# D times x of a Mamba-2 block moved from GpSimd to TensorE, into the bank of the mix

## The chip, the cores and the metric

The kernel runs on all 8 cores of one Trainium2 chip. The metric is the device time in microseconds of the slowest core; a lower number is better. Cores 0 to 3 form one die, cores 4 to 7 the other.

## The reference, cut to what matters

Two layers run over x of shape 4 x 1024 x 256. The first is a masked cross attention (16 heads of 64) onto 77 context rows, followed by a layer norm. The second is a Mamba-2 block and then a second cross attention. The change lies in the Mamba-2 block:

```python
def _mamba2_block(x, ...):
    zxbcdt = _rms(x, norm_w) @ in_proj_w          # z 512, xBC 512+128+128, dt 8
    dt = softplus(zxbcdt[..., -8:] + dt_bias)
    xBC = silu(conv_b + causal conv of 4 taps over xBC)
    xh, Bm, Cm = split(xBC)                       # xh: 8 heads of 64
    decay = exp(dt * -exp(A_log)); dbx = dt * xh
    ys = scan(h = h*decay + dbx outer Bm; y = h . Cm)
    y = ys + D_skip[None, None, :, None] * xh     # one factor for each head
    u = _rms(y * silu(z), gnorm_w)
    return x + u @ out_proj_w
```

## The kernel before, in words

Each core owns 512 tokens of one batch row, four tiles of 128 tokens, and works through four earlier tiles as well, since the scan's state has to arrive from there. Tiles 0 to 3 are called carried: they only feed the state. Tiles 4 to 7 are full: they give output. All data are fp32.

The program is software pipelined by hand. A round i runs, on each engine, a list of steps, and a step with lag n works on tile i-n. The lists (`steps` for rounds 0 to 8, `last_steps` for rounds 9 to 12) set the order on each engine, and each engine takes its queue strictly in that order. Semaphores between the engines do the rest. DMA plays no part after the weights have come: SP's queue only brings the next x and mask and stores results.

The scan is done per tile of 128 tokens as matrix products. In the names of the code, with lines of the profile:

- TensorE: `turn_x` (L1232) transposes x's four 128x128 blocks, `decays` and `decays_between` (L1244 to L1302) give sums of the decay exponents, `inherit` (L1214) applies the old state, `mix` (L1269) makes the part of y from inside the tile, 8 heads of 128x128 by 128x64 into the PSUM bank `y_ps`, `add_state` (L1223) makes the state's increment, `turn_u` (L1290) transposes the gated y, and `project_out` (L1310) multiplies by out_proj. Between them stand the first attention (L1125 to L1142), the input projection (L1163, L1184, L1194) and the second attention (`turn_xn` L1257, `scores1` L1281, `attend1` L1142). An fp32 matmul shows as two MATMUL instructions, so `mix` shows as x16; a transpose shows as one.
- VectorE: `mix` (L835) multiplies the decay matrices by the masked scores, `from_state` (L857) moves the state's part of y out of PSUM into `inter`, `gate` adds y's two parts (L883) and multiplies by the gate (L886). `hn_norm` (L841), `xn_norm` (L779), the three convolution taps of x (L937), the softplus of dt (L902 to L925), `conv_out` (L785) and `next_state` (L863) stand in the same queue.
- ScalarE: `x_move` (L607) copies the transposed x to `x_tok`; the exponentials are L558, L634 and L639; `u_square` is L654.
- GpSimd (POOL): `x_dt` (L430) makes dt times x, `x_tail` (L467, L468) and `state_tail` (L486) scale for the state, `seg_in` (L530) lays out the decays of a tile as 128x1024, each `rstd` is a pair L439 and L441, and `conv_bc` (L517, L520) does the taps of B and C.

The two steps that the change removes are on GpSimd. `x_skip` (L435, last step of a round, lag 3) writes D times x into `y`; `skip_add` (L492, lag 4) adds `inter` to it. VectorE's `gate` then adds `y_ps`:

```python
            def gate(t):
                of_t = y[:, t - PRE, :]
                dve.wait_ge(y_done, full(t + 1))
                dve.wait_ge(inter_skip, full(t + 1))
                dve.tensor_tensor(of_t, of_t, y_ps[:, :], ALU.add).then_inc(y_sum, 1)
```

`full(n)` counts the full tiles among the first n. TensorE's list has `turn_xn` ahead of `mix` in every round, and in rounds 9 and 10 `add_state` behind it; `turn_u` of the same tile follows later in the round.

Of the kernel before, what the change touches and what calls it, by code (L numbers as in the profile page):

```python
# [13 lines left out]
ALU = mybir.AluOpType  # L14
# [51 lines left out]
for _name, _n in (("bv", J0), ("bk", J0), ("bq", J0), ("nw", KD), ("gw", JX), ("lw", KD), ("lb", KD), ("cb", JALL),  # L66
                  ("cw", JALL * TAPS)):
    COLS[_name] = slice(sum(s.stop - s.start for s in COLS.values()), sum(s.stop - s.start for s in COLS.values()) + _n)
ROWS = {}
for _name, _n in (("gamma", D), ("beta", D), ("bo", D), ("dt_bias", HM), ("A_log", HM), ("D_skip", HM), ("bounds", 2)):  # L70
    ROWS[_name] = slice(sum(s.stop - s.start for s in ROWS.values()), sum(s.stop - s.start for s in ROWS.values()) + _n)
# [88 lines left out]
def build(nc, a, out):  # L160
    ctx = ExitStack()
    with ctx:
# [3 lines left out]
        def sem(name):  # L166
            return ctx.enter_context(nc.semaphore(name))
# [36 lines left out]
        after = sb("after", [P, P])  # L204
        mhalf = sb("mhalf", [P, 1])
# [189 lines left out]
        def _(pool):  # L395
# [130 lines left out]
            def seg_in(t):  # L526
# [12 lines left out]
            steps = [(h_scale, 2), (skip_add, 4), (state_tail, 4), (halo, 2), (residual, 1), (seg_in, 3),  # L539
                     (u_scale, 4), (conv_bc, 2), (x_weight, 3), (y0_scale, 1), (x_dt, 3), (x_tail, 3), (x2_scale, 4), (x_skip, 3)]  # L540
            last_steps = [(h_scale, 2), (state_tail, 4), (skip_add, 4), (halo, 2), (seg_in, 3), (conv_bc, 2), (u_scale, 4), (x_dt, 3),
                          (x2_scale, 4), (x_tail, 3), (x_skip, 3)]
            whole_only, carried_only = {x_dt, x_skip, skip_add, seg_in, u_scale, x2_scale}, {x_tail, state_tail}
# [7 lines left out]
        def _(act):  # L551
# [197 lines left out]
        def _(dve):  # L749
# [321 lines left out]
        def _(pe):  # L1071
# [377 lines left out]
```

## Time and profile before

| what | us |
|---|---|
| median of 3 runs | 279.6 (279.31 to 282.04) |
| the profiled execution's own time | 278.38 |
| its span, slowest core (core 4) | 276.6 |
| spans of the 8 cores | 271.9 to 276.6 |
| PE busy on core 4 | 239.9 (87%) |
| DVE busy | 198.8 (72%) |
| ACT busy | 119.3 (43%) |
| POOL busy | 104.1 (38%) |

The rows that follow come from the profiled execution, on core 4. The span runs from the first instruction to the last; 1.8 us of the execution's own time lie outside it. PE is TensorE, DVE is VectorE, ACT is ScalarE, POOL is GpSimd. TensorE's clock has two levels, 1.2 and 2.4 GHz; a granted clock of 1.00 is the higher, 0.50 the lower, and numbers between are means over a stretch.

### The profile page before, as it was taken

The numbers are of one execution on the slowest core, as the hardware profiler recorded it, in microseconds if no ns is written. First come the engines' busy times: TensorE is split into PE (matmuls) and PEld (weight loads), VectorE is DVE, ScalarE is ACT, GpSimd is POOL, SyncE is SP. The second block draws the span as 40 slices with busy tenths as digits, with TensorE's granted clock in tenths as the row PEclk, the third lists the DMA queues.
The fourth block names the chain that finished last, engine by engine and source line by source line (L and its number), as shares of the span: only waits on it lengthen the run. The fifth ranks groups of instructions, "written<-read, shape, count | busy, mean of one in ns | idle before, by whom it ended". The sixth has DMA issues, their size and how long they took to land. (4 is left out here: it accounts for less than half of the span.)

```text
span 276.6 us, 3799 instructions; the slowest of 8 cores (271.9 to 276.6 us)
## 1 busy us (share of the span) xinstructions
PE 239.9 (87%) x1157; PEld 184.1 (67%) x1157; DVE 198.8 (72%) x501; ACT 119.3 (43%) x332; POOL 104.1 (38%) x172
## 2 busy tenths in 40 slices
PE   8988299988987989979889889599939989599895
PEld 6966287775946847659577477287818757467683
DVE  5488422287887959989879889884885789855651
ACT  0372021244625467555564564517333663241621
POOL 9100400102613144345344354492687545632200
PEclk9999759999996899999979979959995999779999
DMA  5889600101010010010000000000000000000000
GB/s 144 229 277 302 193 0 0 42 0 30 13 28 11 1 25 18 0 39 2 22 20 0 19 2 0 19 0 4 0 0 0 4 1 0 19 0 23 0 21 19
DMA packets 10676, 10.56 MB, mean 38 GB/s; under 512 B 1824, under 2 KB 10016, under 8 KB 10656
## 3 DMA queue, kind: packets, MB, share of 16 engines
q1 hardware_dynamic: 10368, 10.27, 12.8%
q8 instruction: 10, 0.16, 0.2%
q14 instruction: 10, 0.08, 0.1%
q10 hardware_dynamic: 288, 0.04, 0.1%
HBM read 9.79 MB, written 0.52 MB: 37 GB/s over the span
## 5 line engine op out<-in xcount | busy, mean ns | idle before, releaser
L1142 PE MATMUL ps<-vo,pT 128*128 128x256 f32 (+1 forms) x200 | 47.5, 385 | 1.0 <-ACT pT L564 1.0
L1142 PEld LDWEIGHTS ps<-vo,pT 128*128 128x128 f32 (+1 forms) x200 | 37.3, 194 | 8.4 <-issue 4.0
L1125 PE MATMUL ps<-qk,xT 128*128 128x462 f32 (+1 forms) x96 | 37.1, 508 | 0.6 <-DVE qk L986 0.6
L937 DVE SCALAR_TENSOR_TENSOR xbc<-raw,cols,xbc 128x128 f32<-128x128 f32 x96 | 36.6, 396 | 1.1 <-ACT xbc L668 1.1
L1163 PEld LDWEIGHTS ps<-hnT,w_in 128*128 128x128 f32 x180 | 26.8, 228 | 7.2 <-ACT hnT L659 5.3
L1163 PE MATMUL ps<-hnT,w_in 128*128 128x128 f32 x180 | 28.6, 318 | 1.6 <-ACT hnT L659 1.4
L439 POOL TENSOR_SCALAR st<-st 128x1 f32<-128x1 f32 x24 | 5.9, 244 | 55.6 <-ACT junk L601 31.9
L1125 PEld LDWEIGHTS ps<-qk,xT 128*128 128x128 f32 x96 | 17.9, 191 | 13.3 <-issue 11.0
L558 ACT ACTIVATE sc<-sc 128x462 f32<-128x462 f32 (+1 forms) x32 | 16.4, 526 | 23.6 <-DVE sc L762 23.1
L517 POOL TENSOR_TENSOR bc_part<-raw,cols 128x128 f32<-128x128 f32 (+1 forms) x24 | 12.3, 513 | 20.8 <-ACT xbc L668 19.6
L762 DVE TENSOR_TENSOR sc<-ps,mx 128x462 f32<-128x462 f32 (+1 forms) x32 | 17.9, 559 | 2.3
L756 DVE TENSOR_REDUCE mx<-ps 128x6 f32<-128x462 f32 (+1 forms) x32 | 17.6, 550 | 1.8 <-PE ps L1129 1.0
L668 ACT ACTIVATE xbc<-raw,cols 128x128 f32<-128x128 f32 x44 | 18.7, 484 | 0.5
L520 POOL TENSOR_TENSOR xbc<-xbc,bc_part 128x128 f32<-128x128 f32 (+1 forms) x24 | 17.6, 732 | 1.9
L524 POOL TENSOR_TENSOR xb<-xb,rv 128x256 f32<-128x256 f32 x8 | 5.8, 727 | 28.0 <-DMA xb<-in_x 28.0
L564 ACT COPY pT<-ps 128x512 f32<-128x512 f32 (+1 forms) x28 | 12.9, 490 | 7.9 <-PE ps L1135 7.7
L1135 PE MATMUL ps<-ident,sc 128*128 128x128 f32 (+1 forms) x100 | 15.3, 286 | 0.8 <-DVE vo L986 0.5
L1135 PEld LDWEIGHTS ps<-ident,sc 128*128 128x128 f32 (+1 forms) x100 | 12.3, 147 | 5.3 <-issue 2.7
L441 POOL TENSOR_TENSOR st<-st,mhalf 128x1 f32<-128x1 f32 x24 | 13.2, 551 | 2.0
L877 DVE TENSOR_TENSOR sc<-sc,sm 128x1232 f32<-128x1232 f32 x8 | 13.5, 1684 | 0.1
L805 DVE SCALAR_TENSOR_TENSOR h<-hg,st,rv 128x256 f32<-128x256 f32 x8 | 5.3, 660 | 10.0 <-POOL st L441 10.0
L868 DVE TENSOR_REDUCE sm<-sc 128x16 f32<-128x1232 f32 x8 | 11.5, 1432 | 1.4 <-ACT sc L558 1.4
(173 smaller groups left out, 487.6 us busy)
## 6 DMA issues: line engine op xcount, KB each, us to landing
w_in<-in_in_proj SPq DMA_DIRECT2D x1, 1288.0 KB, 19.7
wk<-in_Wk SPq DMA_DIRECT2D x4, 256.0 KB, 4.9
wqT<-in_WqT SPq DMA_DIRECT2D x2, 512.0 KB, 8.5
xT<-in_xT SPq DMA_DIRECT2D x8, 128.0 KB, 2.2
wv<-in_Wv SPq DMA_DIRECT2D x1, 1024.0 KB, 12.2
wo<-in_Wo SPq DMA_DIRECT2D x1, 1024.0 KB, 15.9
xb<-in_x SPq DMA_DIRECT2D x8, 128.0 KB, 2.2
w_out<-in_out_proj SPq DMA_DIRECT2D x1, 512.0 KB, 13.2
```

The source lines that it names most:

```text
L441: pool.tensor_tensor(dst, dst, mhalf[:, :], ALU.pow).then_inc(done, 1)
L520: pool.tensor_tensor(x, x, bc_part[:, 0:c - JB, :], ALU.add).then_inc(bc_tap[k], 1)
L558: return act.activation(sc[:, h0 * SK:h1 * SK], sc[:, h0 * SK:h1 * SK], ACT.Exp)
L668: e = act.activation(xbc[:, t % 3, j, :], raw[:, j, HALO:], ACT.Identity, bias=cb[:, j:j + 1], scale=cw[:, j, HALO:TAPS])
L756: dve.tensor_reduce(mx[:, h0:h1], ps[g][:, 0:(h1 - h0) * SK].rearrange("p (h k) -> p h k", k=SK), axis=AX_X, op=ALU.max).then_inc(mxs[g], 1)
L762: dve.tensor_tensor(sc[:, h0 * SK:h1 * SK].rearrange("p (h k) -> p h k", k=SK), ps[g][:, 0:(h1 - h0) * SK].rearrange("p (h k) -> p h k", k ...
L877: dve.tensor_tensor(s, s, sm0[:, :].unsqueeze(2).to_broadcast([P, H0, SK]), ALU.mult).then_inc(s0_prob, 1)
L937: i = dve.scalar_tensor_tensor(x, raw[:, j, k - 1:k - 1 + P], cw[:, j, k - 1:k], x, ALU.mult, ALU.add)
L1125: pe.matmul(ps[g][:, 0:w], xT[:, k, :], qk0[:, k, h0 * SK:h0 * SK + w], start=(k == 0), stop=False)
L1135: m = pe.transpose(dst[0:rows, i * P:(i + 1) * P], sc[:, k * P:k * P + rows], ident[:, :])
L1142: m = pe.matmul(acc, pT[0:rows, k, :], vo[0:rows, k * D:(k + 1) * D], start=(k == 0), stop=(k == len(kts) - 1))
L1163: m = pe.matmul(ps[6 + g][:, c:c + P], w_in[:, k, DI + j * P:DI + (j + 1) * P], hnT[:, k, :], start=(k == 0), stop=(k == KD - 1))
```

## The change

D times x is no longer made by GpSimd. Ahead of the loop GpSimd builds `skip`, four 128x128 matrices with D of each channel on the diagonal, from the identity and a new column block `dk` of the loaded constants. In `mix`, TensorE first multiplies x (channels on partitions, `xbc`, before its transpose) by these matrices, four fp32 matmuls of 128x128 by 128x128, with the first one opening the accumulation in `y_ps`; the eight matmuls of the mix add to it. `x_skip` and `skip_add` are gone, and `gate` adds `inter` and `y_ps` directly.

```diff
-            def x_skip(t):
-                pool.wait_ge(x_moved, t + 1)
-                pool.tensor_tensor(by_head(y[:, t - PRE, :]), by_head(x_tok), per_head(dskip), ALU.mult).then_inc(xd_ready, 1)
...
-            def skip_add(t):
-                of_t = y[:, t - PRE, :]
-                pool.wait_ge(xd_ready, full(t + 1))
-                pool.wait_ge(inter_scaled, full(t + 1))
-                pool.tensor_tensor(of_t, of_t, inter, ALU.add).then_inc(inter_skip, 1)
...
+            pool.wait_ge(ld_cols, 16)
+            for j in range(JX):
+                pool.tensor_scalar(skip[:, j, :], ident[:, :], dk[:, j:j + 1], None, ALU.mult).then_inc(skip_ready, 1)
...
             def x_move(t):
                 act.wait_ge(x_turned, t + 1)
                 act.wait_ge(dbx_ready, full(t))
-                act.wait_ge(xd_ready, full(t))
...
-                dve.wait_ge(inter_skip, full(t))
+                dve.wait_ge(y_sum, full(t))
...
             def gate(t):
                 of_t = y[:, t - PRE, :]
                 dve.wait_ge(y_done, full(t + 1))
-                dve.wait_ge(inter_skip, full(t + 1))
-                dve.tensor_tensor(of_t, of_t, y_ps[:, :], ALU.add).then_inc(y_sum, 1)
+                dve.wait_ge(inter_scaled, full(t + 1))
+                dve.tensor_tensor(of_t, inter, y_ps[:, :], ALU.add).then_inc(y_sum, 1)
...
                 pe.wait_ge(y_sum, full(t))
+                pe.wait_ge(skip_ready, JX)
+                for j in range(JX):
+                    pe.matmul(y_ps[:, j * P:(j + 1) * P], xbc[:, t % 3, j, :], skip[:, j, :], start=(j == 0), stop=False)
                 for g in (1, 0):
                     pe.wait_ge(mix_ready[g], full(t + 1))
                     for hd in range(g * HM // 2, (g + 1) * HM // 2):
                         m = pe.matmul(y_ps[:, hd * DP:(hd + 1) * DP], seg[:, t % 2, hd * P:(hd + 1) * P],
-                                      dbx[:, t % FULL, hd * DP:(hd + 1) * DP], start=True, stop=True)
+                                      dbx[:, t % FULL, hd * DP:(hd + 1) * DP], start=False, stop=(hd == HM // 2 - 1))
                 m.then_inc(y_done, 1)
```

On TensorE, at the boundary of rounds 8 and 9 (tile 5), before the change. L1214 is `inherit`, L1257 `turn_xn`, L1269 the mix, L1150 `turn_hn`, L1223 `add_state`:

```order
L1310 MATMUL ps<-w_out,uT 128x256 x4
L1302 MATMUL ps<-seg,after 128x512 x2
L1214 MATMUL ps<-state,xbc 128x512
L1257 MATMUL ps<-ident,xn 128x128 x2
L1269 MATMUL ps<-wqT,seg 128x64 x8
L1150 MATMUL ps<-ident,hn 128x128 x2
L1223 MATMUL ps<-dbxt,b_tok 128x512
```

and the same place after it, with the same steps under new line numbers (here a matmul is counted once, not twice):

```order
L1306 MATMUL ps<-w_out,uT 128x256 x4
L1298 MATMUL ps<-seg,after 128x512 x2
L1207 MATMUL ps<-state,xbc 128x512
L1250 MATMUL ps<-ident,xn 128x128 x2
L1261 MATMUL ps<-skip,xbc 128x128 x4
L1265 MATMUL ps<-wqT,seg 128x64 x8
L1143 MATMUL ps<-ident,hn 128x128 x2
L1216 MATMUL ps<-dbxt,b_tok 128x512
```

The four new matmuls stand directly ahead of the mix, behind the transposes of `turn_xn`; nothing else moves.

On GpSimd, the end of round 9 and the start of round 10 (tile 6, then `seg_in` of tile 7, L530), before. L467 and L468 are `x_tail`, L435 is `x_skip`, L486 `state_tail`, L492 `skip_add`:

```order
L430 TENSOR_TENSOR wqT<-x_tok,dt_a 128x512
L439 TENSOR_SCALAR st<-st 128x1
L441 TENSOR_TENSOR st<-st,mhalf 128x1
L467 TENSOR_TENSOR dbxt<-wqT,ecs 128x512
L468 TENSOR_TENSOR ecs<-ecs 128x8
L435 TENSOR_TENSOR wv<-x_tok,rv 128x512
L486 TENSOR_TENSOR state<-state,ecs 128x512
L492 TENSOR_TENSOR wv<-wv,inter 128x512
L530 TENSOR_TENSOR seg<-tri,dt_a 128x1024
```

and after:

```order
L431 TENSOR_TENSOR wqT<-x_tok,dt_a 128x512
L436 TENSOR_SCALAR st<-st 128x1
L438 TENSOR_TENSOR st<-st,mhalf 128x1
L464 TENSOR_TENSOR dbxt<-wqT,ecs 128x512
L465 TENSOR_TENSOR ecs<-ecs 128x8
L483 TENSOR_TENSOR state<-state,ecs 128x512
L521 TENSOR_TENSOR seg<-tri,dt_a 128x1024
```

`seg_in` now follows `state_tail` at once; before, it stood behind `skip_add`, which waits for VectorE's `from_state` of the same round.

## Rows read from the trace of the kernel before

**Rows 1.** Span and mean granted clock of the slowest core.

```profile
core 4: 276.6 us, clock 0.920
```

**Rows 2.** The chain that ended last: start, length, engine, tile, line.

```profile
235.39 1.92 POOL wv L492
...
253.08 1.28 POOL wv L492
```

**Rows 3.** Windows of 2 us, TensorE: busy (instructions), granted clock, DMA.

```profile
180.00:182.00 2.00, 1.61 (x10) 0.72 0.00 0
...
186.00:188.00 2.00, 2.00 (x7) 0.58 0.04 8
...
208.00:210.00 2.00, 2.00 (x13) 0.54 0.00 0
...
238.00:240.00 2.00, 0.24 (x1) 0.72 0.00 0
```

**Rows 4.** Timeline of tile 4, round 8 (in brackets idle before, and its releaser).

```profile
178.72 2.13 DVE L835 TENSOR_TENSOR seg<-seg,gm 128x512 f32<-128x512 f32 x2
...
180.27 1.48 POOL L435 TENSOR_TENSOR wv<-x_tok,rv 128x512 f32<-128x512 f32 x1
...
180.39 3.21 PE L1269 MATMUL ps<-wqT,seg 128*128 128x64 f32 x16 [2.07 <-DVE seg L835]
...
183.21 1.27 POOL L492 TENSOR_TENSOR wv<-wv,inter 128x512 f32<-128x512 f32 x1
183.28 1.35 DVE L841 TENSOR_SCALAR hn<-h,st 128x256 f32<-128x256 f32 x1 [0.72 <-POOL st L441]
```

**Rows 5.** Timeline: eight halves of fp32 128x128x128 matmuls, at either clock.

```profile
189.19 1.06 PE L1163 MATMUL ps<-hnT,w_in 128*128 128x128 f32 x8
...
212.68 1.91 PE L1163 MATMUL ps<-hnT,w_in 128*128 128x128 f32 x8
```

**Rows 6.** Timeline of tile 5, round 9.

```profile
206.16 1.04 POOL L435 TENSOR_TENSOR wv<-x_tok,rv 128x512 f32<-128x512 f32 x1
206.23 1.12 DVE L779 TENSOR_SCALAR xn<-x,st 128x256 f32<-128x256 f32 x1 [0.72 <-POOL st L441]
...
207.41 0.44 PE L1257 MATMUL ps<-ident,xn 128*128 128x128 f32 x2 [3.12 <-DVE xn L779]
...
212.93 0.69 DVE L863 TENSOR_TENSOR state<-state,ps 128x512 f32<-128x512 f32 x1 [2.19 <-PE ps L1223]
```

**Rows 7.** Timeline of tile 6, rounds 9 and 10.

```profile
229.75 0.40 DVE L779 TENSOR_SCALAR xn<-x,st 128x256 f32<-128x256 f32 x1
...
230.07 1.13 DVE L937 SCALAR_TENSOR_TENSOR xbc<-raw,cols,xbc 128x128 f32<-128x128 f32 x1
...
233.44 0.87 DVE L937 SCALAR_TENSOR_TENSOR xbc<-raw,cols,xbc 128x128 f32<-128x128 f32 x3
...
236.26 0.30 PE L1282 MATMUL ps<-mrow,ones 65*128 65x308 bf16 x1
237.26 1.89 POOL L530 TENSOR_TENSOR seg<-tri,dt_a 128x1024 f32<-128x1024 f32 x1
237.40 0.69 DVE L883 TENSOR_TENSOR wv<-wv,ps 128x512 f32<-128x512 f32 x1 [0.63 <-POOL wv L492]
238.12 1.58 DVE L886 TENSOR_TENSOR wv<-wv,wk 128x512 f32<-128x512 f32 x1
...
239.75 1.11 PE L1290 MATMUL ps<-ident,wv 128*128 128x128 f32 x4 [3.20 <-DVE wv L886]
...
242.62 0.60 ACT L607 COPY x_tok<-ps 128x512 f32<-128x512 f32 x1
...
245.97 1.88 PE L1302 MATMUL ps<-seg,after 128*128 128x512 f32 x4
```

**Rows 8.** Timeline of tile 7, round 11.

```profile
255.91 0.42 PEld L1290 LDWEIGHTS ps<-ident,wv 128*128 128x128 f32 x4 [0.27 <-DVE wv L886]
```

**Rows 9.** GpSimd's longest wait for x, all at the start.

```profile
POOL xb L524 <- DMA xb<-in_x: 28.0, 6, 22.0
```

More of the change, by code:

```diff
@@ L65 @@
 COLS = {}
-for _name, _n in (("bv", J0), ("bk", J0), ("bq", J0), ("nw", KD), ("gw", JX), ("lw", KD), ("lb", KD), ("cb", JALL),
+for _name, _n in (("bv", J0), ("bk", J0), ("bq", J0), ("nw", KD), ("gw", JX), ("lw", KD), ("lb", KD), ("dk", JX), ("cb", JALL),
                   ("cw", JALL * TAPS)):
@@ L69 @@
 ROWS = {}
-for _name, _n in (("gamma", D), ("beta", D), ("bo", D), ("dt_bias", HM), ("A_log", HM), ("D_skip", HM), ("bounds", 2)):
+for _name, _n in (("gamma", D), ("beta", D), ("bo", D), ("dt_bias", HM), ("A_log", HM), ("bounds", 2)):
     ROWS[_name] = slice(sum(s.stop - s.start for s in ROWS.values()), sum(s.stop - s.start for s in ROWS.values()) + _n)
@@ L177, in build @@
         rv = sb("rv", [P, ROWS["bounds"].stop])
-        gamma, beta, bo, dtb, a_neg, dskip, bounds = (
-            rv[:, ROWS[n]] for n in ("gamma", "beta", "bo", "dt_bias", "A_log", "D_skip", "bounds"))
-        bv, bk, bq, nw, gw, lw, lb, cb = (cols[:, COLS[n]] for n in ("bv", "bk", "bq", "nw", "gw", "lw", "lb", "cb"))
+        gamma, beta, bo, dtb, a_neg, bounds = (
+            rv[:, ROWS[n]] for n in ("gamma", "beta", "bo", "dt_bias", "A_log", "bounds"))
+        bv, bk, bq, nw, gw, lw, lb, dk, cb = (cols[:, COLS[n]] for n in ("bv", "bk", "bq", "nw", "gw", "lw", "lb", "dk", "cb"))
         cw = cols[:, COLS["cw"]].rearrange("p (j k) -> p j k", k=TAPS)
@@ L204, in build @@
         after = sb("after", [P, P])
+        skip = sb("skip", [P, JX, P])
         mhalf = sb("mhalf", [P, 1])
@@ L292, in build @@
             sem(n) for n in ("cs_done", "cs_exp", "total_ready", "gm_ready"))
-        dbx_ready, dbxt_ready, xd_ready = sem("dbx_ready"), sem("dbxt_ready"), sem("xd_ready")
+        dbx_ready, dbxt_ready, skip_ready = sem("dbx_ready"), sem("dbxt_ready"), sem("skip_ready")
         weight_ready = sem("weight_ready")
         y_done, inter_done, delta_done = sem("y_done"), sem("inter_done"), sem("delta_done")
-        inter_scaled, inter_skip, y_sum, yg_ready, yg_sq, yg_eps, yg_rms = (
-            sem(n) for n in ("inter_scaled", "inter_skip", "y_sum", "yg_ready", "yg_sq", "yg_eps", "yg_rms"))
+        inter_scaled, y_sum, yg_ready, yg_sq, yg_eps, yg_rms = (
+            sem(n) for n in ("inter_scaled", "y_sum", "yg_ready", "yg_sq", "yg_eps", "yg_rms"))
         state_decay, state_new, state_ready = sem("state_decay"), sem("state_new"), sem("state_ready")
@@ L538, in _ @@
             pool.wait_ge(consts, 4)
[L539 to L543, printed above, removed]
+            pool.wait_ge(ld_cols, 16)
+            for j in range(JX):
+                pool.tensor_scalar(skip[:, j, :], ident[:, :], dk[:, j:j + 1], None, ALU.mult).then_inc(skip_ready, 1)
+            steps = [(h_scale, 2), (state_tail, 4), (halo, 2), (residual, 1), (seg_in, 3),
+                     (u_scale, 4), (conv_bc, 2), (x_weight, 3), (y0_scale, 1), (x_dt, 3), (x_tail, 3), (x2_scale, 4)]
+            last_steps = [(h_scale, 2), (state_tail, 4), (halo, 2), (seg_in, 3), (conv_bc, 2), (u_scale, 4), (x_dt, 3),
+                          (x2_scale, 4), (x_tail, 3)]
+            whole_only, carried_only = {x_dt, seg_in, u_scale, x2_scale}, {x_tail, state_tail}
             run_steps(FIRST, steps, whole_only, carried_only)
@@ L1414 @@
         "cols": np.concatenate([columns(i[f"L0_xattn_{n}"]) for n in ("bv", "bk", "bq")]
-                               + [columns(i[f"L1_xattn_{n}"]) for n in ("m_norm_w", "gnorm_w", "ca_ln_w", "ca_ln_b", "conv_b")]
+                               + [columns(i[f"L1_xattn_{n}"]) for n in ("m_norm_w", "gnorm_w", "ca_ln_w", "ca_ln_b")]
+                               + [columns(np.repeat(i["L1_xattn_D_skip"], DP)), columns(i["L1_xattn_conv_b"])]
                                + [conv_w], axis=1),
@@ L1431, in of_core @@
         limit = np.float32(np.finfo(np.float32).max if half else 0.0)
-        rows = [i[f"L0_xattn_{n}"] for n in ("gamma", "beta", "bo")] + [i[f"L1_xattn_{n}"] for n in ("dt_bias", "A_log", "D_skip")]
+        rows = [i[f"L0_xattn_{n}"] for n in ("gamma", "beta", "bo")] + [i[f"L1_xattn_{n}"] for n in ("dt_bias", "A_log")]
         arrays = dict(weights)
```

## The prediction
> **What bounds the kernel now.** I read the spans first: core 4 is the slowest and the one shown, and its mean clock of 0.920 says that TensorE did not have its full clock all the time [rows 1]. Then the chain that ended last. From 203 us on it passes from engine to engine, and GpSimd's `skip_add` stands in it at tiles 6 and 7, with 1.92 and 1.28 us [rows 2]. That is the visible price of the two operations, but each engine's idle time and TensorE's clock decide what their removal is worth. The windows show that clock: it falls to its lower level, 1.2 GHz, at about 180.9, 208.1 and 238.9 us (0.72 over two us is 0.56 of them low, 0.54 nearly all) and it is back at about 187.7 after the first fall [rows 3]. Each fall comes behind an idle stretch of TensorE: 2.07 us ahead of the mix of tile 4 [rows 4], 3.12 ahead of `turn_xn` in round 9 [rows 6], 3.20 ahead of `turn_u` of tile 6 [rows 7]. A low stretch of 6.8 us (180.9 to 187.7) holds 3.4 us of full-clock work. So I walk through the four full tiles, and ask in each what ends last and whether the idle time is still there.
>
> A second thing is to be seen in the timeline: VectorE's operations on SBUF alone stretch while GpSimd runs. L779 takes 0.40 us with GpSimd quiet [rows 7] and 1.12 us beside `x_skip` [rows 6]; it ends 0.15 us after `x_skip` does. L937 took 1.13 us beside another `x_skip` and 0.29 each in a free row of three; L886 took 1.58 beside `seg_in` [rows 7], and ended 0.55 us after it. L883, of the same size but with an input in PSUM, took 0.69 beside the same `seg_in`. So which GpSimd operation lies beside which VectorE operation matters as much as their sum.
>
> **The change part by part.** The new work on TensorE is four fp32 matmuls of 128x128x128 per full tile, eight MATMUL rows. The input projection has this very shape: 1.06 us for eight at the high clock, 1.91 at the low [rows 5].
>
> Start of the program: GpSimd builds `skip` behind the scaling of w_in. Four operations on 128x128 elements; the stretch of 22.0 us in which GpSimd waits for x lies right behind them [rows 9], so even at `x_skip`'s price of 1.04 us each for 128x512 they fit five times. Cost 0. The wait for `skip_ready` is met long before the first mix. The waits that replaced `inter_skip` look one tile back or at `inter` itself, and `x_move` loses one; none can be last. L883 keeps its form, one input from SBUF and one from PSUM, 0.69.
>
> Tile 4. TensorE is free at 178.3 and waits 2.07 us for the first half of L835 [rows 4]; dt times x, the last thing that the new matmuls have to wait for, is there at 178.5. They lie in this idle time: cost 0, at 1.06 of 2.07 us, and about 1.0 us of idle time remains, in two pieces. I take it that the clock then stays up, since the idle stretch that brought the fall is halved. What follows waits for VectorE's `hn_norm`: L841 starts at 183.28, behind GpSimd's rstd, which stood behind `x_skip` (1.48 us), and takes 1.35 beside `skip_add` [rows 4]. Without `x_skip` the rstd comes 1.1 us earlier, but `state_tail`, now next, holds VectorE in its place, so I take 184.0 for the end instead of 184.63. TensorE then starts `turn_hn` at about 184.1; until now it could not before about 184.9: the mix took 3.21 us at the falling clock, to 183.6 [rows 4], and eight transposes at the low clock stand between. That is 0.8 us. From 184.9 to 187.7 it did 1.4 us of work in 2.8, that is 1.4 more. Everything to 204 us hangs on this, TensorE being busy without a gap until 202. Tile 4: -2.2. Its bounds: 0, if the clock falls nevertheless, and -3.4 - 0.6 = -4.0, if the whole low stretch came back with the earlier `hn_norm`.
>
> Tile 5. `xn_norm` loses its `x_skip`: 1.12 becomes 0.40 plus a little of the small rstd now beside it, -0.6. But here TensorE has `turn_xn` ahead of the mix in its queue and waits for `xn_norm` [rows 6], so the four matmuls can't use the 3.12 us of idle time: they come after it, on the path, since VectorE idles 2.19 us for `add_state` behind the mix (L863 from L1223). What is queued behind them is the mix, `turn_hn`, `add_state` and the projection of tile 7. The price is 1.06 if they run before the clock falls and 1.91 if after; the fall came 0.7 us after TensorE had started again, so I take the middle, 1.5. `skip_add` here ends before the mix and cost nothing. Tile 5: +0.9, bounds +0.4 and +1.3.
>
> Tile 6. The mix runs at the high clock, +1.06 us; TensorE's next wait is 3.20 us ahead of `turn_u`, and `scores1`, which ended at 236.56, moves to 237.6. Hidden. On VectorE's side `skip_add` ends last: L883 waits 0.63 for it, and L886 is held until 239.70 by `seg_in` [rows 7]. Beside L937 and the operation behind it stood first `x_skip`, then `state_tail`; now only the latter does, so one hold goes, 1.13 less 0.29, -0.84 at the point where tile 7's dt is ready. But `seg_in` of tile 7 waits for just that, and nothing stands in front of it now; it starts at 232.8, among the last three L937, and holds the last two for its 1.89 us. VectorE's row is then: last L937 at 235.5 (234.31 before), 0.35 for the output add, 0.65 for `from_state`, 0.95 for `conv_out`, 0.7 each for `next_state`, L883 and L886, which is free of `seg_in`: 239.5 instead of 239.7. Tile 6: -0.2. Idle time of TensorE: 3.2 less 1.06 less 0.2, 1.9 us, near the 2.07 after which the clock fell at tile 4; I take it that it falls here still. Bounds: +0.3, and -2.0 if nothing is held.
>
> Tile 7. The four matmuls stand on the path: mix, `scores1` and `turn_u` follow without a gap. `skip_add`'s 1.28 us no longer count, but VectorE was only 0.27 us behind TensorE [rows 8], so that is all that comes back. Tile 7: +1.06 - 0.27 = +0.8, bounds +0.3 (half hidden) and +1.9 (low clock).
>
> The sum is -2.2 + 0.9 - 0.2 + 0.8 = -0.7 us, against the execution's own 278.4 (span 276.6): 277.7. The median of the runs stands 1.2 us above that execution, so I put 278.9 against 279.6.
>
> **The rivals.**
>
> Second fall avoided. If 1.9 us of idle time at tile 6 don't bring the clock down either, the work from `turn_u` on runs at full clock. L1302 stood at 245.97; it also waits for ScalarE's copy of x (L607, done at 243.2) [rows 7], so 2.7 us come back and no more: -3.4, 276.2. For it: the number is smaller than any idle stretch that brought a fall. Against: only just, and one of eight cores where it falls sets the time.
>
> Clock falls as before (slower). The new matmuls fill 1.06 us ahead of tile 4's mix but 1 us stays idle, together with what lay before `inherit`. If the clock still goes down there, the 2.2 us stay lost and the added matmuls remain: +1.5, 281.1. The place is the 2.07 us of idle time, the price is the 2.2, and the point is whether the granted clock between 181 and 187 us stays 1.00. For it: some idle time remains; against: all the cores are so alike that a halving should carry all of them over.
>
> `seg_in` doesn't hold VectorE. If the layout of tile 7's decays started after the last L937, or only stretched it, VectorE would come to L886 2.0 us earlier than I have it, TensorE would hardly idle ahead of `turn_u`, and the clock wouldn't fall: -0.7 - 2.0 - 2.7 = -5.4, 274.2. Against: three rows of three kinds show the hold [rows 6, 7]. The Trainium skill, GPSIMD Engine Reference, section Key points, names the same cause: GpSimd shares its SBUF interfaces with VectorE, in contention with VectorE instructions that have two SBUF inputs or run in a 2-port mode. L937 is of the first kind, so by that rule this rival should not occur; the trace agrees with L937's 1.13 us.
>
> **How the numbers follow.** The forecast (one fall of three gone) has 0.45, its own range 277.8 to 280.0 from the bounds of tiles 5 and 7. The second fall avoided has 0.25, clock as before 0.18, `seg_in` harmless 0.12. A measurement of this kernel can tell about 1% from no change, 2.8 us. Faster by over 1% needs 276.8 or less: most of the second rival (0.18), nearly all of the last (0.11), and 0.01 of the rest, 0.30. Slower by over 1% needs 282.4, which is the slower rival with tiles 5 and 7 at the low clock as well, 0.08. Within 1%: 0.62. The range runs from 275.2 to 281.6 and leaves out half of the last case, a third of the slower one, and tails.
>
> **What would show it.** Right: granted clock 1.00 between 180 and 187 us, and TensorE's idle time ahead of the mix of tile 4 broken up by eight rows of about 0.12 us; L779 of round 9 near 0.5 us; L883 released by PE or by nothing; one L937 of about 2.2 us beside L521 in round 9; round 11 longer by about 1 us between `turn_xn` and `turn_u`. Wrong: a fall of the clock at tile 4, or a clock that stays up at tile 6, or `seg_in` beside an unstretched L937.

## The result, and the profile after

The changed kernel takes 275.28 us in the median of 4 runs (274.01 to 276.82), the kernel before 279.46 in runs of the same series. The ratio is 0.988 (0.984 to 0.992): 3.4 us faster. (The two medians lie 4.2 us apart; I go by the ratio.) The change run once more, beside other runs of the kernel before, gave 274.83 us and 0.986 (0.981 to 0.990). The sum said -0.7; the value measured is that of the first rival, -3.4, and lies 0.1 us inside the lower end of the whole range, 275.2. The profiled execution took 275.09 us by its own time. Its spans and clocks, to be held against core 4's 276.6 us and 0.920 [rows 1]:

```profile
core 0: 273.4 us, clock 0.925
core 1: 271.6 us, clock 0.943
...
core 6: 267.8 us, clock 0.949
```

One core alone would mislead here: core 0, the slowest and the one on the page, kept a long fall of the clock at tile 4. Cores 2 and 6 have a fall of 3.4 us there, which begins 0.7 us after the start of `inherit` and costs them nothing, and the five others have none. So I cut each core's trace at the same seven starts of instructions, and take the median of the eight cores for each stretch. "To tile 4" ends where `inherit` of tile 4 starts; tile 4 runs from there to `inherit` of tile 5, tile 5 to the first `decays_between` of round 9, 6a to `turn_u` of tile 6, 6b to `decays_between` of round 10, 7 to `turn_u` of tile 7. "From tile 4" is the sum of all from `inherit` of tile 4 to the end, taken core by core, and its median. In some executions two or four cores show a lower clock throughout: the medians in us are of all runs, the ratios leave most such runs out, and the stretches leave those cores out (in three experiments below).

| kernel (us) | to tile 4 | tile 4 | tile 5 | 6a | 6b | 7 | end | from tile 4 | ratio of the runs |
|---|---|---|---|---|---|---|---|---|---|
| before | 174.03 | 25.97 | 22.74 | 14.19 | 6.15 | 9.96 | 20.62 | 99.3 | 1 |
| after | 175.32 | 23.22 | 23.41 | 13.38 | 3.33 | 10.85 | 20.58 | 95.1 | 0.988 |
| forecast of the change | | -2.2 | +0.9 | -0.2 (6a, 6b) | | +0.8 | 0 | -0.7 | |

Tile 4 gave 2.8 us, tile 5 cost 0.7, tile 6 gave 0.8 and 2.8, tile 7 cost 0.9. In the chain that ended last no GpSimd work on D stands any more; two of its pieces are the new matmuls, of tiles 5 and 7 ([rows 2] had `skip_add` at tiles 6 and 7):

```profile
205.27 1.71 PE ps L1261 x8
...
247.79 0.89 PE ps L1261 x8
```

On core 1 tile 4 went as the sum had it, but for an earlier `hn_norm`. Timeline of TensorE, against [rows 4]:

```profile
176.76 1.10 PE L1207 MATMUL ps<-state,xbc 128*128 128x512 f32 x2 [1.56 <-ACT seg L632]
178.10 1.16 PE L1261 MATMUL ps<-skip,xbc 128*128 128x128 f32 x8 [0.25 <-POOL wqT L431]
179.84 2.00 PE L1265 MATMUL ps<-wqT,seg 128*128 128x64 f32 x16 [0.57 <-DVE seg L828]
```

The 2.07 us of idle time ahead of the mix are now 0.25 and 0.57, with the new matmuls between, and the mix takes 2.00 us where it took 3.21. VectorE's queue on core 1 shows the earlier `hn_norm`, 1.13 us long beside `state_tail`, where it had been 1.35 beside `skip_add`:

```profile
181.04 1.72 POOL L483 TENSOR_TENSOR state<-state,ecs 128x512 f32<-128x512 f32 x1
...
181.78 1.13 DVE L834 TENSOR_SCALAR hn<-h,st 128x256 f32<-128x256 f32 x1
```

The windows of the same core (busy, instructions, granted clock) show 1.00 through the stretch that [rows 3] had at 0.72 and 0.58, and the fall at tile 5 that is still there:

```profile
180.00:182.00 2.00, 2.00 (x19) 1.00 0.00 0
182.00:184.00 2.00, 1.75 (x11) 1.00 0.00 0
...
204.00:206.00 2.00, 2.00 (x13) 0.52 0.00 0
```

Core 0 at the same place: the clock fell at 175.7, ahead of the first new matmul, behind an idle stretch of 2.01 us before `inherit`. Eight rows take 2.08 us there and the mix 3.54; its tile 4 took 26.7 us, against 23.2 to 23.3 on the seven others. Cores 2, 3 and 6 had the same 2.01 us ahead of `inherit`; the clock fell on 2 and 6 and held on 3.

```profile
174.43 1.10 PE L1207 MATMUL ps<-state,xbc 128*128 128x512 f32 x2 [2.01 <-ACT seg L632]
175.78 2.08 PE L1261 MATMUL ps<-skip,xbc 128*128 128x128 f32 x8 [0.25 <-POOL wqT L431]
177.65 3.54 PE L1265 MATMUL ps<-wqT,seg 128*128 128x64 f32 x16
```

Tiles 5 to 7 on core 0, to be read against [rows 6 to 8]:

```profile
204.12 0.41 DVE L772 TENSOR_SCALAR xn<-x,st 128x256 f32<-128x256 f32 x1 [0.72 <-POOL st L438]
204.59 0.69 PE L1250 MATMUL ps<-ident,xn 128*128 128x128 f32 x2 [2.41 <-DVE xn L772]
205.07 1.91 PE L1261 MATMUL ps<-skip,xbc 128*128 128x128 f32 x8
...
212.46 0.69 DVE L856 TENSOR_TENSOR state<-state,ps 128x512 f32<-128x512 f32 x1 [3.58 <-PE ps L1216]
...
232.12 2.51 DVE L930 SCALAR_TENSOR_TENSOR xbc<-raw,cols,xbc 128x128 f32<-128x128 f32 x3
232.28 1.94 POOL L521 TENSOR_TENSOR seg<-tri,dt_a 128x1024 f32<-128x1024 f32 x1 [1.70 <-DVE dt_a L918]
...
235.54 0.96 DVE L778 SCALAR_TENSOR_TENSOR xbc<-th,xbc 128x768 f32<-128x768 f32 x1
...
237.73 0.69 DVE L879 TENSOR_TENSOR wv<-wv,wk 128x512 f32<-128x512 f32 x1
238.47 0.66 PE L1286 MATMUL ps<-ident,wv 128*128 128x128 f32 x4 [1.50 <-DVE wv L879]
...
240.88 0.60 ACT L600 COPY x_tok<-ps 128x512 f32<-128x512 f32 x1
241.80 1.88 PE L1298 MATMUL ps<-seg,after 128*128 128x512 f32 x4
...
250.45 0.69 DVE L876 TENSOR_TENSOR wv<-inter,ps 128x512 f32<-128x512 f32 x1 [1.70 <-PE ps L1265]
```

At tile 5 `xn_norm` is down to 0.41 us, but the matmuls behind it ran at the low clock, 1.91 us, and VectorE's idle time ahead of L856 grew from 2.19 to 3.58. At tile 6 the three taps lie beside `seg_in` and take 2.51 us. TensorE's idle time ahead of `turn_u` fell from 3.20 to 1.50 us, and the windows from 236 to 242 us, where [rows 3] had the third fall, read:

```profile
236.00:238.00 2.00, 0.98 (x5) 1.00 0.12 42
238.00:240.00 2.00, 1.53 (x15) 1.00 0.00 0
240.00:242.00 2.00, 2.00 (x11) 1.00 0.00 0
```

L1298 then starts 0.3 us after ScalarE's copy of x, the limit that the rival had named; in the chain it comes right behind TensorE's own `project_out` (L1306), so the copy was near and not last. Only core 5 still has a fall there, of 3.4 us, and its 6b took 4.9 us, not 3.3. At tile 7 VectorE, which had come 0.27 us late, waits 1.70 us for the mix.

### The profile page after: what moved, and what is told of

Its sections match the earlier page's. It is cut to its first block and busy times, and to the rows that moved or that the text cites. A ratio compares the mean times of both kernels' runs of the same rounds, so it can differ in the third digit from the quotient of the medians.

```text
span 273.4 us, 3855 instructions; the slowest of 8 cores (267.8 to 273.4 us)
## 1 busy us (share of the span) xinstructions
PE 241.1 (88%) x1189; PEld 187.3 (69%) x1189; DVE 198.9 (73%) x501; ACT 119.1 (44%) x332; POOL 97.6 (36%) x168
## 5 line engine op out<-in xcount | busy, mean ns | idle before, releaser
L930 DVE SCALAR_TENSOR_TENSOR xbc<-raw,cols,xbc 128x128 f32<-128x128 f32 x96 | 38.7, 418 | 1.1 <-ACT xbc L661 1.1
L1156 PEld LDWEIGHTS ps<-hnT,w_in 128*128 128x128 f32 x180 | 25.8, 222 | 6.9 <-ACT hnT L652 5.3
L1156 PE MATMUL ps<-hnT,w_in 128*128 128x128 f32 x180 | 27.6, 311 | 1.7 <-ACT hnT L652 1.4
L552 ACT ACTIVATE sc<-sc 128x462 f32<-128x462 f32 (+1 forms) x32 | 16.4, 526 | 23.8 <-DVE sc L755 23.4
L511 POOL TENSOR_TENSOR xbc<-xbc,bc_part 128x128 f32<-128x128 f32 (+1 forms) x24 | 18.6, 777 | 1.9
L870 DVE TENSOR_TENSOR sc<-sc,sm 128x1232 f32<-128x1232 f32 x8 | 13.4, 1670 | 0.1
## 6 DMA issues: line engine op xcount, KB each, us to landing
wv<-in_Wv SPq DMA_DIRECT2D x1, 1024.0 KB, 10.8
```

The source lines that it names most:

```text
L511: pool.tensor_tensor(x, x, bc_part[:, 0:c - JB, :], ALU.add).then_inc(bc_tap[k], 1)
L552: return act.activation(sc[:, h0 * SK:h1 * SK], sc[:, h0 * SK:h1 * SK], ACT.Exp)
L870: dve.tensor_tensor(s, s, sm0[:, :].unsqueeze(2).to_broadcast([P, H0, SK]), ALU.mult).then_inc(s0_prob, 1)
L930: i = dve.scalar_tensor_tensor(x, raw[:, j, k - 1:k - 1 + P], cw[:, j, k - 1:k], x, ALU.mult, ALU.add)
L1156: m = pe.matmul(ps[6 + g][:, c:c + P], w_in[:, k, DI + j * P:DI + (j + 1) * P], hnT[:, k, :], start=(k == 0), stop=(k == KD - 1))
```

## The experiments

The two halves of the change apart came first, with two other places for the new matmuls.

**TensorE's work alone.** Into the kernel before, four products of the new shape, whose result the mix overwrites:

```diff
                 pe.wait_ge(y_sum, full(t))
+                for j in range(JX):
+                    pe.matmul(y_ps[:, j * P:(j + 1) * P], xbc[:, t % 3, j, :], ident[:, :], start=True, stop=True)
```

> The kernel before with one thing added: four fp32 matmuls of 128x128x128 (x by the identity) ahead of each mix, into y_ps, overwritten by the mix. GpSimd keeps x_skip and skip_add. Theory: the larger part of the gain comes from TensorE's clock. Then the clock no longer falls at tile 4, and the stretch from inherit of tile 4 to inherit of tile 5 shrinks from 26.0 us to about 24 on most cores; tile 5 costs about +1.3 (22.8 to 24); in tile 6 the wait ahead of turn_u shrinks only by the mix's 1.06, to 2.1 us, so it may go either way (20.4, or 17.6 without the fall); tile 7 +0.8. Total 277.5 to 281, median about 279. Rival (the gain is that of the GpSimd work taken away): adding TensorE work alone can only cost, +1 us at tile 4 hidden, +1.5 at tile 5, +0.8 at tile 7: 281.5 or more, with the falls where they were.

278.61 us, 1.004 (0.999 to 1.008), as the theory had it; the rival's 281.5 is out. The clock held at tile 4 on six cores (24.6 us, not 26.0), fell at tile 5 for 10.2 us on all (24.7), and held at 6b on five (3.3). So the added work by itself wins two falls back on most cores, and pays for it in tiles 5 and 7 (10.8). Core 0's timeline has the mix at full speed, and then TensorE waits 1.51 us for `hn_norm`, which GpSimd's rstd releases, and that stands behind `x_skip`.

```profile
180.21 2.00 PE L1271 MATMUL ps<-wqT,seg 128*128 128x64 f32 x16 [0.57 <-DVE seg L835]
...
183.20 1.34 DVE L841 TENSOR_SCALAR hn<-h,st 128x256 f32<-128x256 f32 x1 [0.72 <-POOL st L441]
...
184.59 0.44 PE L1150 MATMUL ps<-ident,hn 128*128 128x128 f32 x2 [1.51 <-DVE hn L841]
```

**The removal alone.** The changed kernel without the four matmuls and their matrices, so D times x is left out:

```diff
-                for j in range(JX):
-                    pe.matmul(y_ps[:, j * P:(j + 1) * P], xbc[:, t % 3, j, :], skip[:, j, :], start=(j == 0), stop=False)
...
-                                      dbx[:, t % FULL, hd * DP:(hd + 1) * DP], start=False, stop=(hd == HM // 2 - 1))
+                                      dbx[:, t % FULL, hd * DP:(hd + 1) * DP], start=True, stop=True)
```

> The changed kernel without the four matmuls and without the building of skip: D times x is left out of y altogether. Theory: without the matmuls TensorE idles 2.3 us ahead of the mix of tile 4, so the clock falls there again and that stretch is back at 25.4 to 26 us; tile 5 gains 1.5 against the changed kernel; at tile 6 the idle time ahead of turn_u is 1 us longer than in the changed kernel and the fall may return on several cores; tile 7 is 0.95 shorter. Against the changed kernel: +2.5 -1.5 -0.95 and 0 to +3 at tile 6: 275 to 278.5. Rival (the GpSimd work is the gain): taking TensorE's work away on top can only help, 275.3 less 1.5 less 0.95 = 272.8 or less.

276.83 us; the ratio, 0.989 (0.977 to 1.002), is too wide to tell from no change. Over the six cores tile 4 stays at 25.8, with its fall and the 2.07 us of idle time; tile 5 gains 1.0; 6a gains 0.8; the third fall stays on five of the six, at 5.0 or 6.5. An earlier `hn_norm` alone gives next to nothing at tile 4: it ends 6.1 us after the start of `inherit` (7.4 before), but TensorE, at the low clock, starts `turn_hn` only 7.1 to 8.3 us after it. Of tile 4's -2.8, -1.3 is the work alone, -0.2 at most the removal alone, and the rest, 1.3, comes only with both.

**The matmuls behind the mix.** Same work, not in the idle time:

```diff
-                for j in range(JX):
-                    pe.matmul(y_ps[:, j * P:(j + 1) * P], xbc[:, t % 3, j, :], skip[:, j, :], start=(j == 0), stop=False)
                 for g in (1, 0):
...
+                for j in range(JX):
+                    m = pe.matmul(y_ps[:, j * P:(j + 1) * P], xbc[:, t % 3, j, :], skip[:, j, :], start=False, stop=(j == JX - 1))
```

> The changed kernel with the four matmuls behind the eight of the mix instead of ahead of them; same work, same bank. Theory: they no longer stand in the idle time ahead of tile 4's mix. The clock falls there as in the kernel before, and the matmuls run at the low clock: the stretch from inherit 4 to inherit 5 goes from 23.2 back to 26 us or more. The other stretches are unchanged within 0.3 us. Total about 275.3 + 2.8 = 278.1. Rival: the place is of no matter, because VectorE's hn_norm and not the clock sets this stretch: 275.3 to 276.3.

277.67 us, 0.998 (0.993 to 1.002). Tile 4 has its fall on all eight cores and takes 26.9 us; 6b is 3.3 on seven cores all the same, since the place within `mix` makes no difference to the idle time ahead of `turn_u`. Core 1, timeline and windows:

```profile
175.59 2.79 PE L1262 MATMUL ps<-wqT,seg 128*128 128x64 f32 x16 [2.07 <-DVE seg L828]
178.18 2.02 PE L1266 MATMUL ps<-skip,xbc 128*128 128x128 f32 x8
```

```profile
176.00:178.00 2.00, 2.00 (x14) 0.63 0.03 8
178.00:180.00 2.00, 2.00 (x11) 0.50 0.00 0
```

This is the run that settles the clock at tile 4: the same instructions, 3.7 us more for the stretch, with the idle stretch of 2.07 us whole. (Of the 3.7, 2.0 us are the matmuls themselves, which now stand on the path at the low clock.)

**The matmuls ahead of `turn_xn`.** They can then use tile 5's idle time as well:

```diff
+            def add_skip(t):
                 pe.wait_ge(cs_exp, t + 1)
                 pe.wait_ge(gm_ready, full(t + 1))
                 pe.wait_ge(y_sum, full(t))
                 pe.wait_ge(skip_ready, JX)
                 for j in range(JX):
                     pe.matmul(y_ps[:, j * P:(j + 1) * P], xbc[:, t % 3, j, :], skip[:, j, :], start=(j == 0), stop=False)
+
+            def mix(t):
...
-            last_steps = [(turn_xn, 5), (mix, 4), (turn_hn, 2), (add_state, 4), (project_bc, 2), (project_dt, 2),
+            last_steps = [(add_skip, 4), (turn_xn, 5), (mix, 4), (turn_hn, 2), (add_state, 4), (project_bc, 2), (project_dt, 2),
```

> The changed kernel with the four matmuls one step earlier in TensorE's list, ahead of turn_xn. In round 9 they then lie in the 2.4 us of idle time ahead of turn_xn. Theory: tile 5 no longer pays 1.5 to 1.9 us for them, and since the idle time is cut to 1.4 us the clock may stay up there too; the stretch from inherit 5 to decays_between of tile 6 goes from 23.4 to 21.8, or to about 19 without the fall. Tiles 4, 6 and 7 unchanged. Total 273.5, or 271 without the fall. Rival: VectorE and not TensorE's add_state sets tile 5, less than 0.5 us gained: 275.

270.98 us, 0.972 (0.961 to 0.983). On the four cores that the stretches use, tile 5 takes 20.3 us (23.4 in the change) with no fall; one of the four, core 7, has falls of 3.4 us at tile 4 and at 6b. Core 0:

```profile
200.23 1.05 PE L1259 MATMUL ps<-skip,xbc 128*128 128x128 f32 x8
202.81 0.44 PE L1250 MATMUL ps<-ident,xn 128*128 128x128 f32 x2 [1.52 <-DVE xn L772]
203.08 1.90 PE L1267 MATMUL ps<-wqT,seg 128*128 128x64 f32 x16
```

**`seg_in` behind the taps.** The change, with one line in `seg_in`:

```diff
                 pool.wait_ge(a_ready, t + 1)
+                pool.wait_ge(tap[3], t + 1)
```

> The changed kernel with one more wait: seg_in waits until VectorE has made the last tap of x of its tile, which decides only in round 10 (tile 7); there it no longer starts among the last three L930. Theory (GpSimd holds VectorE's operations on SBUF alone): the three L930 take 0.9 us together instead of 2.5, seg_in then lies beside the two operations that read PSUM, which it doesn't hold, and beside conv_out, which it holds for up to 1 us. L879 ends 0.5 us earlier; the stretch from decays_between of round 9 to turn_u of tile 6 goes from 13.4 to 12.9. Total 274.8. Rival (what stretched L930 was not seg_in, or the time is only moved): the stretch stays at 13.4 or grows, as seg_in itself comes later.

274.21 us, 0.982 (0.975 to 0.990), which by itself can't be told from the change's 0.988. But 6a goes from 13.4 to 12.7 us on every core, and the rest stays. Core 1 shows the taps free of `seg_in`; `seg_in` now lies beside `conv_out` (L779 in this kernel, L778 above), which takes 1.93 us in place of 0.96:

```profile
229.00 0.87 DVE L931 SCALAR_TENSOR_TENSOR xbc<-raw,cols,xbc 128x128 f32<-128x128 f32 x3
230.00 1.90 POOL L522 TENSOR_TENSOR seg<-tri,dt_a 128x1024 f32<-128x1024 f32 x1 [2.54 <-DVE dt_a L919]
...
230.78 1.93 DVE L779 SCALAR_TENSOR_TENSOR xbc<-th,xbc 128x768 f32<-128x768 f32 x1
...
234.68 0.66 PE L1287 MATMUL ps<-ident,wv 128*128 128x128 f32 x4 [0.83 <-DVE wv L880]
```

So the hold is real, 2.51 us against 0.87 for the three taps, but of these 1.6 us only 0.7 reach the end: the hold is moved, not gone.

**Both edits together.**

> Both edits together: the four matmuls ahead of turn_xn, and seg_in behind the last tap. Theory: the two lie in different stretches and add: tile 5's stretch at 20.3, the stretch to turn_u of tile 6 at 12.9, total 270.4. Rival: with less to do TensorE idles longer somewhere and the clock falls once more, 272 or more.

272.36 us, 0.975 (0.967 to 0.983), and in a later series, with the same kernel:

> The kernel of e6 once more, unchanged, on the chip of e9 and with more rounds, so that the two can be compared. The stretches stay at 23.2, 21.0, 12.7, 3.3, 10.8 and 20.6; the time is about 0.972 of that of the kernel before.

270.86 us, 0.970 (0.966 to 0.974). The stretches agree in both: tile 4 23.2, tile 5 21.0, 6a 12.7, from tile 4 on 91.7 and 91.7. The theory that the two edits add up missed: it had 20.3 for tile 5 and 270.4 in all. A fall of 3.4 us is back at tile 5, on seven of eight cores in the first run and six in the second (on one of them late), though TensorE's idle stretch ahead of `turn_xn` is 1.52 us as it was with the early matmuls alone, where none of the four cores had a fall. It costs the 0.7 us that `seg_in` gave, and 91.7 is also what the early matmuls have alone. That is the rival's one more fall, but not for its reason, since the idle stretch is no longer; why the clock falls here and not there stays open. In the second run three cores had a fall of 3.4 us at tile 4 as well (24.3 us).

**The matmuls ahead of `inherit`,** one round earlier, in the idle time that lies before it:

```diff
-                     (project_out, 4), (decays_between, 3), (inherit, 3)]
+                     (project_out, 4), (decays_between, 3), (add_skip, 3), (inherit, 3)]
```

> The changed kernel with the four matmuls at the end of the round before, ahead of inherit, where TensorE also idles (1 to 2 us for ScalarE's exponentials). Theory: as with the matmuls ahead of turn_xn, nothing stands between turn_xn and the mix, so the stretch of tile 5 is 20.3 to 21.3; but the idle time ahead of turn_xn stays whole, 2.4 us less the shift of inherit, so the clock falls there on some cores, which brings that stretch to 22. At tile 4 the idle time ahead of the mix is whole again, 2 us less the 1 us by which inherit comes later. Total 271 to 274. Rival (only the amount of matmul work counts, not where it lies): the same as the changed kernel, 275.

274.61 us, 0.986 (0.978 to 0.994): by the runs the time of the change itself, which was the rival's forecast (the theory had 271 to 274). By the stretches it is 1.5 us shorter from tile 4 on (93.6 for 95.1), so the amount of work isn't all that counts. Tile 4 is 22.7 us on four cores and 23.9 on four that have a fall of 3.4 us: the idle stretch ahead of the mix is whole again, 1.62 us on core 1. Tile 5 has its fall (21.9). Filling the earlier gap is worth less than filling the later one.

```profile
175.45 1.13 PE L1259 MATMUL ps<-skip,xbc 128*128 128x128 f32 x8 [1.12 <-issue]
...
179.06 1.97 PE L1267 MATMUL ps<-wqT,seg 128*128 128x64 f32 x16 [1.62 <-DVE seg L828]
```

**`x_skip` put back as work without use.** The change, with x_skip's multiplication in its old place and its result overwritten by `gate`; `skip_add` stays away:

```diff
+            def x_skip(t):
+                pool.wait_ge(x_moved, t + 1)
+                pool.tensor_tensor(by_head(y[:, t - PRE, :]), by_head(x_tok), per_head(a_neg), ALU.mult).then_inc(xd_ready, 1)
```

> The changed kernel with GpSimd's x_skip put back as dead work: the same operation on the same data (with other factors), its result overwritten by gate; skip_add stays away. Theory (holds): hn_norm of round 8 and xn_norm of round 8 are behind or beside x_skip again. The stretch of tile 4 grows from 23.2 by 0.5 to 1.4, that of tile 5 from 23.4 by 0.7, and in round 9 x_skip and state_tail both hold L930 and its follower: 13.4 to 14.2. Total about 277.5. Rival (GpSimd had time to spare; only skip_add in the chain mattered): no stretch moves by more than 0.3, 275.3.

279.47 us, 1.000 (0.994 to 1.005): by the runs all of the gain is gone, 2 us more than the theory had. By the stretches 2.8 of the 4.2 us are gone (97.9, for 95.1 in the change and 99.3 before). Tile 4 +1.0 against the change, tile 5 +1.1, 6a +0.8 (14.2, the value of before), and a fall of 3.4 us at 6b on five cores, +1.7, which the theory didn't have. On core 1 `hn_norm` starts 6.1 us after `inherit`, in the change 5.0, behind the rstd and that behind `x_skip`:

```profile
178.89 1.48 POOL L437 TENSOR_TENSOR wv<-x_tok,rv 128x512 f32<-128x512 f32 x1
...
181.90 1.12 DVE L840 TENSOR_SCALAR hn<-h,st 128x256 f32<-128x256 f32 x1 [0.71 <-POOL st L443]
```

So on GpSimd's side `x_skip` is most of what paid. `skip_add`, of which two pieces stood in the chain [rows 2], is worth 0.4 us at tile 4 and 0.2 at tile 5 (24.6 and 24.7 with the work alone, 24.2 and 24.5 here), and 0.8 from tile 4 on (98.7 and 97.9); its absence did not hold the clock up at 6b.

**Tile 5 kept warm.** Both edits, and four more matmuls at tile 5 alone, overwritten by the next four:

```diff
+                for j in range(JX if t == PRE + 1 else 0):
+                    pe.matmul(y_ps[:, j * P:(j + 1) * P], xbc[:, t % 3, j, :], skip[:, j, :], start=True, stop=True)
```

> The kernel of e6 with the four matmuls made twice for tile 5 alone (the first four are overwritten): 1.06 us of dead work in the idle time ahead of turn_xn of round 9. Theory: with the early matmuls 1.3 us of idle time is left there, and 1.2 us ahead of inherit, and seven cores of e6 still show a fall of 3.4 us; the dead work cuts the idle time to 0.3 us, so no core shows one, and the stretch of tile 5 is 20.3 on all (21.0 before). Total 0.7 less than e6 on the same chip. Rival (the 20.3 and 21.0 differ by something else than the clock, and dead work only costs): the same as e6 or up to 1 us more.

270.74 us, 0.971 (0.968 to 0.974). The fall at tile 5 is gone on all eight cores, and the stretch is 20.3 on all, 0.7 shorter than with the same kernel without the extra work:

```profile
200.59 1.05 PE L1260 MATMUL ps<-skip,xbc 128*128 128x128 f32 x8
201.49 1.06 PE L1262 MATMUL ps<-skip,xbc 128*128 128x128 f32 x8
203.16 0.44 PE L1251 MATMUL ps<-ident,xn 128*128 128x128 f32 x2 [0.62 <-DVE xn L773]
```

The time of the slowest core is no better than the 270.86 us beside it, where the theory had 0.7 less. The stretch to tile 4 varies over the cores of one execution by 3 to 9 us, and 0.7 us are lost in that.

**The change again,** in the series with the last two:

> The changed kernel once more on the same chip, as the base for e9 and e10. Theory: 0.985 of the kernel before; stretches 23.2, 23.4, 13.4, 3.3, 10.8, 20.6 on most cores, with tile 4's fall back on a core or two, as core 0 had it, where the fall starts before the new matmuls do.

274.83 us, as told above. No core has a fall at tile 4 (23.2 to 23.3) nor at 6b, so the falls of cores 0, 2 and 6 at tile 4 and of core 5 at 6b don't come in every execution.

**The matrices built four times.** The kernel before, with sixteen operations like the four that build `skip`:

> The kernel before with the building of skip added to GpSimd at its place, four times over (16 operations into a buffer that nothing reads); nothing else is changed. The stretch up to the first turn_hn took 65.9 us (median of the cores) before and 67.2 after the change. Theory (GpSimd waits 18 us for x behind this work, and VectorE waits for TensorE and the weights beside it): the stretch stays within what the cores spread, 65 to 67.6, and the later stretches are those of the kernel before; ratio 1.00. Rival (the building costs at the start): four times 0.6 to 1.3 us, a first turn_hn at 68.5 or later, ratio 1.01.

280.56 us, beside 280.28 for the kernel before (278.91 to 281.72). They cost nothing that can be seen: the first `turn_hn` starts at 66.4 us in the median of the cores (65.9 before, 67.2 in the change), where the rival had 68.5 or later. GpSimd's timeline on core 1 of the change has the four at 33.93 us, and a wait of 18.04 us for x behind them; the sixteen here leave a wait of 10.72. In the change:

```profile
33.93 2.35 POOL L532 TENSOR_SCALAR skip<-ident,cols 128x128 f32<-128x128 f32 x4
54.32 0.73 POOL L515 TENSOR_TENSOR xb<-xb,rv 128x256 f32<-128x256 f32 x1 [18.04 <-DMA xb<-in_x]
```

And here:

```profile
30.37 9.29 POOL L543 TENSOR_SCALAR skip<-ident,cols 128x128 f32<-128x128 f32 x16
50.38 0.73 POOL L525 TENSOR_TENSOR xb<-xb,rv 128x256 f32<-128x256 f32 x1 [10.72 <-DMA xb<-in_x]
```

All stretches side by side:

| kernel (us) | to tile 4 | tile 4 | tile 5 | 6a | 6b | 7 | from tile 4 | ratio |
|---|---|---|---|---|---|---|---|---|
| work alone | 174.7 | 24.6 | 24.7 | 14.2 | 3.3 | 10.8 | 98.7 | 1.004 |
| removal alone | 175.6 | 25.8 | 21.8 | 13.4 | 5.7 | 10.0 | 96.2 | 0.989 |
| behind the mix | 175.2 | 26.9 | 23.5 | 13.4 | 3.3 | 10.9 | 98.6 | 0.998 |
| ahead of `turn_xn` | 175.8 | 23.2 | 20.3 | 13.4 | 3.3 | 10.8 | 91.7 | 0.972 |
| `seg_in` later | 175.2 | 23.2 | 23.3 | 12.7 | 3.3 | 10.8 | 94.0 | 0.982 |
| both (first run) | 175.1 | 23.2 | 21.0 | 12.7 | 3.3 | 10.8 | 91.7 | 0.975 |
| both, kept warm | 174.8 | 23.2 | 20.3 | 12.7 | 3.3 | 10.8 | 91.0 | 0.971 |
| ahead of `inherit` | 175.4 | 23.2 | 21.9 | 13.4 | 3.3 | 10.8 | 93.6 | 0.986 |
| `x_skip` without use | 174.9 | 24.2 | 24.5 | 14.2 | 5.0 | 10.9 | 97.9 | 1.000 |
| the change again | 175.6 | 23.2 | 23.7 | 13.4 | 3.3 | 10.8 | 95.1 | 0.986 |
| built four times | 175.5 | 26.0 | 23.0 | 14.2 | 6.1 | 10.0 | 99.7 | |

## Why the prediction was right in part

**Start of the program.** Cost 0, as said: GpSimd waits 18 us for x behind the build, and four times the build costs nothing. The stretch to tile 4 was 1.3 us longer in the profile after. It was 174.7 to 175.8 in every experiment, with or without the build, while single cores ran from 171 to 182. Why the one profile of before lies at 174.0 stays open; its cores lie from 172.6 to 177.7, so it is no more than their spread.

**Tile 4, -2.2 said, -2.8 measured.** The step holds: the new work splits the idle time, the clock stays up, and `hn_norm` is held by `state_tail` in place of `skip_add`. The run with the matmuls behind the mix shows the first part, the removal alone and the returned `x_skip` the second. The term was 0.6 us too small, inside its bounds, and the 0.6 is `hn_norm`'s: it ends 6.1 us after the start of `inherit`, where the sum had 6.8 (its 184.0 us, with `inherit` at 177.2 on core 4) and the kernel before 7.4. `state_tail` held it for less than I had put. What I had not weighed is that about half of the gain comes only with both halves together, and that a core can have its fall before the new matmuls start, as core 0 did.

**Tile 5, +0.9 said, +0.7 measured.** `xn_norm` went from 1.12 to 0.41 us, and the matmuls took 1.91 us on the path. The halves measured +2.0 (work alone) and -1.0 (removal alone).

**Tile 6, -0.2 said, -3.6 measured. This is the step that failed,** and in it this sentence: "I take it that it falls here still". The clock stayed up, for 2.8 us, which the rival "Second fall avoided" had priced at 2.7. The hold came as described, and L883 no longer waits for `skip_add`, but VectorE was done with the gate 0.8 us earlier and not 0.2. My times for its row had `seg_in` add 2.0 us to the taps (their end at 235.5 for 234.31, though they came 0.84 earlier); it added 1.6 (2.51 less 0.87). And from the last tap to the end of the gate the row is 3.8 us long, not 4.0. So TensorE idled 1.50 us, where I had 1.9. How much of it is due to which half: 6a is 14.2 with `x_skip` and 13.4 without it as long as `seg_in` keeps its place, so the 0.8 is `x_skip`. Of the idle stretch ahead of `turn_u`, 3.20 us, the work alone takes off 0.9 (2.31 left) and the removal alone 0.8 (2.39 left); together they leave 1.50. Over the runs the clock stayed up there the more often, the shorter that stretch was:

| idle ahead of `turn_u` (us) | kernels | cores on which the clock stayed up at 6b |
|---|---|---|
| 3.20 | before, built four times | 0 of 14 |
| 2.39 | removal alone | 1 of 6 |
| 2.34 | `x_skip` without use | 3 of 8 |
| 2.31 | work alone | 5 of 8 |
| 1.59 | ahead of `inherit` | 7 of 8 |
| 1.50 | the change (twice), behind the mix, ahead of `turn_xn` | 25 of 28 |
| 0.83 | `seg_in` later, both (twice), kept warm | 32 of 32 |

Either half wins some cores over, and only the two together win nearly all. No run had the 1.9 us of my sum at this place; at 1.59 and 1.50 us the fall was gone on most cores.

**Tile 7, +0.8 said, +0.9 measured,** with VectorE idle for 1.70 us and nothing hidden.

**The sum.** By the medians the parts give -2.8 + 0.7 - 0.8 - 2.8 + 0.9 = -4.8; core by core the stretch from tile 4 on is 4.2 us shorter (99.3 less 95.1), for cores differ in where they lose it. The runs gave -3.4 and, repeated, -4.0 (0.0144 of 278.61); of the rest a core with a fall of its own and the start-up stretch can hold 1 us, which is argued and not shown. The forecast's own range, 277.8 to 280.0, missed; the range of all cases, from 275.2, held the 275.28 us by 0.1. That the ratio gives just the rival's -3.4 is in part luck: its step at tile 6 is what happened, but tile 4 and 6a each gave 0.6 more than it counted, and about 1 us of the sum did not reach the runs.

**The rivals.** "Clock falls as before" is out but for core 0: seven cores have tile 4 at 23.2 or 23.3 us, and all eight in the repeated run. "`seg_in` doesn't hold VectorE" is out by the 2.51 and 0.87 us of the taps, with `seg_in` beside them and moved behind them. What it promised, 2.0 us, was too much in any case: the free taps gave 0.7. On the cause, the Trainium skill, GPSIMD Engine Reference, section Key points, has GpSimd and VectorE share SBUF interfaces, with contention for VectorE instructions of two SBUF inputs. The taps are of that kind, and the trace agrees, with their 2.51 us beside `seg_in` and 0.87 without it.

## What to carry to other kernels

Moving a small operation to a busy engine can pay if it lands in that engine's idle time, and the place in its queue is most of the result: the same four matmuls gave 0.998 behind the mix, 0.986 to 0.988 ahead of it and 0.972 ahead of the waiting transposes. Walk through the clock's falls one by one and ask of each what idle stretch precedes it and what the change makes of its length; on a given core a fall comes or it does not, so a sum that puts an idle time close to one known to bring a fall should give both outcomes about equal chances. Two edits that shorten different stretches need not add up, as `seg_in` later and the early matmuls showed. And read the stretches on all cores, since the slowest core of one execution may be the one that behaved differently.

## What the runs showed of the hardware

The falls differed in length and in price: at 6b one of 3.4 us cost 1.7 (5.0 against 3.3), one of 6.8 us cost 2.8. One of 3.4 us cost 1.1 at tile 4 with both edits (24.3 against 23.2), 0.8 at tile 5 (21.1 against 20.3), and nothing on cores 2 and 6 of the change, where it used up the 0.57 us of idle time ahead of the mix. The length of the idle stretch ahead doesn't decide alone: right behind 1.52 us the clock fell on 12 of 16 cores at tile 5 with both edits and on none of four with the early matmuls alone, and behind 1.50 us at tile 6 on 3 of 28; what else decides is not shown. Matmuls whose result is thrown away can pay: 1.06 us of them in the idle stretch of tile 5 took 0.7 us off that stretch, and in the kernel with the work alone they took 1.3 us off tile 4; the time of neither kernel as a whole was better for it. A VectorE operation of two SBUF inputs beside a GpSimd operation looks as if it waited for that one's end: `conv_out` ended 0.8 us after a `seg_in` of 1.90 us and needs 0.96 alone, while `seg_in` kept its own length.
